# Sixteen instead of thirty-two edge tiles per loop body in two edge stages of a graph kernel

**Profiler page.** The page is one execution under the profiler, slowest core; times in us unless marked ns, Lnnn a source line. Parts: engine busy times, 40 slices in busy tenths (PEclk is TensorE's granted clock), DMA queues, the critical chain, the costliest instruction groups (busy, mean ns, idle before and its releaser), DMA issues. The chain is left out here.

```text
span 2450.8 us, 49575 instructions
## 1 busy us (share of the span) xinstructions
PE 1815.8 (74%) x10625; PEld 1373.1 (56%) x10626; DVE 1696.8 (69%) x3955; ACT 561.4 (23%) x988; POOL 1453.6 (59%) x1498
## 2 busy tenths in 40 slices
PE   3938820588888888267787989888885998258993
PEld 2418720455555556234563767666663676258993
DVE  6988890577777777856455767676766566776674
ACT  1200000111111111033201333333332222116661
POOL 0057777577777777677744777777773110307881
PEclk8969965688888887589898999999998999569997
DMA  3103201344444444200002444444434000332225
GB/s 106 39 13 107 76 1 60 72 110 110 110 110 110 110 109 101 50 1 1 1 17 67 106 107 107 106 106 107 106 105 76 1 0 0 102 110 80 84 85 186
DMA packets 218751, 187.11 MB, mean 76 GB/s; under 512 B 152955, under 2 KB 182909, under 8 KB 218368
## 3 DMA queue, kind: packets, MB, share of 16 engines
q0 software_dynamic: 58624, 126.32, 18.8%
q1 hardware_dynamic: 156858, 56.29, 9.3%
q10 hardware_dynamic: 3142, 3.20, 0.4%
HBM read 159.96 MB, written 25.70 MB: 76 GB/s over the span
## 5 line engine op out<-in xcount | busy, mean ns | idle before, releaser
L177 POOL DMA_INDIRECT tab_rec_src<-p_pair,p_place x392 | 428.2, 1092 | 137.8 <-issue 114.8
L910 POOL DMA_INDIRECT p_rows<-tab_gat_rows,p_rec x416 | 410.1, 986 | 141.7 <-issue 124.3
L1621 POOL DMA_INDIRECT p_rows<-tab_msg_rows,p_rec x416 | 397.7, 956 | 154.9 <-issue 125.5
L1086 PE MATMUL banks<-p_msg,p_hot 128*128 128x264 f32 x832 | 312.4, 522 | 6.7 <-DVE large L977 6.6
L1672 DVE TENSOR_TENSOR large<-large,banks 128x257 f32 x416 | 174.4, 419 | 144.7 <-issue 83.1
L1753 PE MATMUL banks<-large,p_hot_t 128*128 x832 | 212.2, 400 | 64.6 <-DVE p_msg L1661 37.0
L1086 PEld LDWEIGHTS banks<-p_msg,p_hot 128*128 128x128 f32 x832 | 179.2, 245 | 94.4 <-DVE large L977 61.1
L1763 PE MATMUL banks<-p_msg,p_hot 128*128 128x257 f32 x832 | 209.0, 388 | 16.8 <-DVE large L1672 16.8
L1753 PEld LDWEIGHTS banks<-large,p_hot_t 128*128 128x128 f32 x832 | 153.1, 194 | 122.0 <-issue 104.9
L977 DVE TENSOR_TENSOR large<-large,banks 128x264 f32 x416 | 178.0, 428 | 32.5 <-issue 5.3
L1028 ACT COPY p_hot_t<-banks 128x512 f32<-128x512 f32 x104 | 60.9, 585 | 510.6 <-PE banks L1065 343.6
(11 more groups left out here) (476 smaller groups left out, 3799.5 us busy)
## 6 DMA issues: line engine op xcount, KB each, us to landing
p_low<-tab_low_rows SPq DMA_DIRECT2D x14, 896.0 KB
p_rec<-tab_rec_gat SPq DMA_DIRECT2D x416, 9.0 KB
p_rows<-tab_gat_rows,p_rec POOLq DMA_INDIRECT x416, 2.8
p_rec<-tab_rec_src SPq DMA_DIRECT2D x416, 1.0 KB
p_rows<-tab_msg_rows,p_rec POOLq DMA_INDIRECT x416, 2.7
tab_rec_src<-p_pair,p_place POOLq DMA_INDIRECT x392
p_w_l<-in_e_w SPq DMA_DIRECT2D x8, 512.0 KB, 6.0
p_w<-in_e_w SPq DMA_DIRECT2D x8, 512.0 KB
```

The costliest lines, as they stand in the source:

```text
L177: nc.gpsimd.indirect_dma_start(table[0:EP, :], bass.IndirectOffsetOnAxis(ap=place[:, s, j:j + 1], axis=0), pair[:, s, j, :], None).then_in ...
L910: nc.gpsimd.indirect_dma_start(rows[:, s, :], None, t["gat_rows"][:, :], bass.IndirectOffsetOnAxis(ap=rec[:, s, 0:1], axis=0)).then_inc(ro ...
L1086: nc.tensor.matmul(k.ps[:, 4 + n, 0:W], hot[:, c * BATCH + n, :], msg[:, c, n, :], start=True, stop=True).then_inc(multiplied, 1)
L1621: nc.gpsimd.indirect_dma_start(rows[:, s, :], None, t["msg_rows"][:, :], bass.IndirectOffsetOnAxis(ap=rec[:, s, 0:1], axis=0)).then_inc(ro ...
```

**Old kernel.**

| | before |
|---|---|
| median time | 2457.62 us (2456.68 to 2474.86) |
| profiled execution, time | 2452.53 us |
| profiled execution, span | 2450.8 us |
| TensorE matmul busy | 1815.8 us (74%) |
| VectorE busy | 1696.8 us (69%) |
| GpSimd busy | 1453.6 us (59%) |
| ScalarE busy | 561.4 us (23%) |
| attention gathers (L910), 416 | 448.4 to 984.1 us |
| message gathers (L1621), 416 | 1336.6 to 1859.8 us |

**Reference program.**

```python
# graph attention: one score per edge and head, softmax over a node's edges
e = jax.nn.leaky_relu(el[src] + er[dst], 0.2)
e = jnp.exp(e - m[dst])
s = jax.ops.segment_sum(e, dst, num_segments=N)
a = e / s[dst]
msg = feat[src] * a[:, :, None]
out = jax.ops.segment_sum(msg, dst, num_segments=N)
...
# message passing
h = jnp.concatenate([x[row], x[col]], axis=-1)
msgs = jax.nn.silu(h @ W1.T + b1) @ W2.T + b2
agg = jax.ops.segment_sum(msgs, row, num_segments=n_nodes)
```

**Patch.** The number of batches in a body, `BSETS`, goes from 8 to 4. All else follows from it: a body covers 16 tiles, there are 26 bodies instead of 13, and the rings of records, rows, one-hots and (in the attention stage) weighted rows have 16 slots. The look-aheads of two and three batches stay.

```diff
 BATCH = 4
-BSETS = 8
+BSETS = 4
 SLOTS = BATCH * BSETS
 BODIES = ST // SLOTS
 assert BODIES * SLOTS == ST and BODIES > 2
```

**Effect.** New time over old: 1.0422, so slower.

| | before | changed |
|---|---|---|
| median time | 2457.62 us (5 runs) | 2559.24 us (5 runs, 2551.87 to 2587.55) |
| ratio, 95% interval | | 1.0422, 1.0382 to 1.0462 |
| profiled execution, span | 2450.8 us | 2585.8 us |
| attention gathers, first to last start | 535.7 us | 570.3 us |
| message gathers, first to last start | 523.2 us | 608.2 us |

The change costs about 102 us. The profiled execution of the changed kernel is the longest of its five, 28 us above the median, and its granted TensorE clock over the whole program is the lowest, 0.839 where the other four have 0.850 to 0.858. So stage times from it say where time went, and the medians say how much: if the message stage lost its 85 us in the median execution too, about 17 us (101.6 - 85.0, an estimate) are left there for all else.

The account below looks back on a forecast made before the run. GpSimd's gathers set the pace before; after the change a record-reload loop would bound the message stage. The sum was 2457.6 + 153 (message stage) + 6.5 (attention body ends) = 2617 us, range 2545 to 2670.

Parts of the forecast that it names:

- main mechanism: Message stage: four record sets make find_places for batch B+3 wait on loads freed by add_rows of B-1, closing a loop.
- two terms of the sum: Added to 2457.6 us: 153 us lost in the message stage and 6.5 us for body ends in the attention stage.
- its 153 us: Message stage: about 1.5 us lost on each of 104 batches, 153 us in all.
- this loop: Message stage: add_rows, record loads, find_places, next add_rows take 4.4 + 2.1 = 6.5 us a batch against 5.03.
- The term from the end of add_rows to landed records: Message stage: four SyncE loads, the fourth starting some 1.9 us on and landing about 2.5 us later, 4.4 us.
- The other part: Message stage, VectorE: from the start of find_places to the end of the next add_rows, 2.1 us.
- no stall on records there: Attention stage: slots freed in pairs, find_places late in its step, only two loads in its loop; no stall expected.
- 6.5 us for 13 more body ends: Attention stage: each body end costs GpSimd a gather of 1.44 us for 0.95; 13 more make 6.5 us.
- The other side: Not slower: loads land early, find_places hardly waits, only body ends paid, about 2470 us; chances faster 0.03, within 1% 0.10.

**Why the prediction was right, and which terms were off.**

The forecast was slower, 2617 us with a range of 2545 to 2670; measured were 2559.24. Direction and main mechanism held; two terms of the sum were mis-sized, and they partly offset each other. The time is 14 us above the lower end of the range. With the message stage's measured 85.0 us for its 153 us the same sum would give 2549 us, near that end, so that the forecast came as close as it did is in part luck.

**The main cause.** With half the slots, the message stage's records for three batches ahead are loaded only after add_rows of the batch just finished, and find_places, in the very next step of VectorE, needs them. The prediction named this loop: add_rows, record loads, find_places, next add_rows. It is the main cause of the measured outcome. With find_places moved behind add_rows, and everything else as changed, the kernel took 2488.65 us instead of 2559.24: 70.6 of the 101.6 us came back by the medians, and find_places waited 7.4 us instead of 160.4. Put alone into the old kernel, by a later release of the records and with all buffers whole, the loop took that kernel from 2457.62 to 2560.19 us.

**Its size, the step that missed by most.** The prediction gave the loop 6.5 us a batch, 1.5 over the old 5.03, and 153 us for the stage. Measured were 5.85 us a batch and 85.0 us for the stage in the two profiled executions; as only the excess over the old pace is lost, 0.65 us too much in the loop were nearly half of the loss forecast. The term from the end of add_rows to landed records was too long: 4.4 us were put there, and three rounds in a row in the changed kernel's trace have 3.71, 4.17 and 4.05 (add_rows ends at 1702.47, 1708.21 and 1714.29, find_places starts at 1706.18, 1712.38 and 1718.34). Two parts of it were off. SyncE's loads follow each other in 0.52 us (1702.65, 1703.18, 1703.69, 1704.21), not in 0.64; the average idle of 0.30 us had mixed other gaps into it. And from the last load to find_places these rounds took 1.97, 2.45 and 2.31 us (loads at 1704.21, 1709.93 and 1716.03), not 2.5, a figure taken from the stage's start up to GpSimd's first gather. The other part, 2.1 us from find_places to the end of add_rows, measured 2.03, 1.91 and 1.91. The Trainium skill, page "DMA: Bandwidth & Descriptors", section "Anatomy of one DMA — SWDGE (gpsimd) path", puts a fixed cost of about 2.0 us on a transfer of GpSimd's path, whatever its size; the 1.97 to 2.45 us here, on SyncE's path, are close to it or somewhat above.

**The shorter loops give something back, which the sum lacked.** The old kernel pauses VectorE about 4 us at each end of a 32-tile loop in the message stage, unseen since the gathers ran on. In the changed kernel no such pause is over 1.0 us. With rings of 16 in loops of two bodies the message gathers took 624.8 us, in loops of one body 608.2: about 17 us less. The Trainium skill, page "Runtime: NRT & Kernel Launch", section "Instruction fetch mechanics", says that a taken branch to code outside the fetched window must first fetch it. The trace agrees as far as it goes: from 1430 to 1830 us, inside the message stage, the queue q14 of instruction fetches carried 47 packets in the old kernel, 40 with two bodies to a loop and none in the changed one, so the pauses and the fetches come and go together; that a pause is such a fetch was not shown by itself.

**The attention stage was under-priced.** The prediction expected no stall on records there and 6.5 us for 13 more body ends. The first half held as far as it was tried by itself: the old kernel with only this stage's records released late took 2459.05 us, ratio 1.0011 (0.9996 to 1.0026). The second was the right suspect, the shorter body, by a wrong reading and at the wrong price. The gather of 1.44 us at 745.16 that was taken for a body end is the 231st of 416, the seventh of its body of 32, so it does not price a body end. The gathers of this stage took 34.6 us more in the profiled execution of the changed kernel, the slowest of five, and 28.6 us more with find_places moved in the message stage, and fell back to 534.4 us once two bodies shared a loop, with rings of 16 in all three. GpSimd's gathers themselves grew by 9.3 us (busy 410.1 to 419.4), near the 6.5 by chance; the rest went with waits for records (GpSimd 43.4 us against 17.4) while TensorE ran slower, at a mean granted clock of 0.73 against 0.82 from 460 to 980 us. In the five traces with loops of 32 tiles (one of them two bodies of 16) this clock was 0.81 or 0.82, in the two with loops of 16 it was 0.73 and 0.76. That the short loop brings this about is shown; how it lowers the clock is not.

**The other side.** Not slower would have needed loads that land before find_places asks. They missed it: find_places waited 160.4 us in 103 waits.

**What to carry to other kernels.**

When a ring is made shorter, count for each consumer how far ahead of the release it asks for the slot: a look-ahead of three batches in a ring of four leaves one batch for the release, the load and its landing, and if the consumer is the engine that also makes the release, the slack is only what lies between the two calls. Where that does not fit, moving the early call behind the release can bring back most of what the lost buffers cost; here one call brought back 70.6 us of 102. And price a body's end on every engine, not only on the one that sets the pace: a pause that is hidden behind a slower engine can come into the open once a loop of waits takes over.

**What the runs showed of the hardware.**

Attention and message stage answer the loop's length with opposite signs. With rings of 16 in both cases, two bodies to a loop (32 tiles) gave gathers of 534.4 us in the attention and 624.8 us in the message stage, one body (16 tiles) 570.3 and 608.2, and the medians are alike (2557.7 and 2559.24). In the attention stage TensorE's granted clock alternates between 1.00 and 0.50 (2.4 and 1.2 GHz). With rings and matmuls unchanged its mean from 460 to 980 us was 0.82 with the long loop and 0.73 with the short one, one trace each; the short loop does not hold it down all the time, as with find_places moved it was 0.73 from 490 to 650 us and 0.82 from 830 to 940 us of one execution. In the message stage it was 0.96 with the short loop and 0.97 with the long one (1500 to 1960 us).
